# A fused test-time-training layer and channel mix on one core: statistics a step earlier, the value bank freed between the gate mixes, other orders on ScalarE

**Profiler page.** The page is one execution under the profiler, slowest core; times in us unless marked ns, Lnnn a source line. Parts: engine busy times, 40 slices in busy tenths (PEclk is TensorE's granted clock), DMA queues, the critical chain, the costliest instruction groups (busy, mean ns, idle before and its releaser), DMA issues.

```text
span 1200.7 us, 21458 instructions
## 1 busy us (share of the span) xinstructions
PE 1176.4 (98%) x7016; PEld 1027.6 (86%) x7016; DVE 911.1 (76%) x1859; ACT 679.3 (57%) x1466; POOL 579.5 (48%) x629
## 2 busy tenths in 40 slices
PE   6899999999999999999999999999999999999998
PEld 5788888888888888888888888888888888888886
DVE  8867877778877778777778777788777787777874
ACT  7655555654566555556555565555565555655553
POOL 2644455535444545455454545454554445553534
PEclk9999999999999999999999999999999999999999
DMA  5111110111101111101111001111011111011000
GB/s 195 36 44 54 44 54 18 44 52 48 48 20 51 44 52 44 52 17 52 44 52 44 33 37 44 52 44 52 17 52 44 52 44 45 25 44 52 26 35 36
DMA packets 29796, 55.39 MB, mean 46 GB/s; under 512 B 2384, under 2 KB 3024, under 8 KB 29776
## 3 DMA queue, kind: packets, MB, share of 16 engines
q1 hardware_dynamic: 28800, 54.53, 12.5%
q10 hardware_dynamic: 976, 0.60, 0.2%
HBM read 38.35 MB, written 16.78 MB: 46 GB/s over the span
## 4 chain that ended last, share of the span: by engine, by line
PE 72%; DVE 19%; issue 7%; ACT 1%; DVEq 0%; POOL 0%; POOLq 0%; ACTq 0%
PE f_ps L1222 43%; DVE mix L916 8%; PE y_ps L1222 8%; PE s_ps L1460 6%; PE a_ps L1222 4%; DVE act L916 3%; DVE g L1043 3%; PE x_ps L1399 2%; PE f_ps L1256 2%; PE b_ps L1429 2%; DVE xkT_lo L832 2%; DVE ypick L1005 1%; PE a_ps L1394 1%; PE b_ps L1366 1%; PE a_ps L1366 1%
## 5 line engine op out<-in xcount | busy, mean ns | idle before, releaser
L1005 DVE TENSOR_TENSOR ypick<-x_ps,pick 128x256 f32<-128x256 f32 x192 | 80.8, 421 | 210.9 <-PE x_ps L1399 210.8
L419 POOL TENSOR_TENSOR v_lo<-v,v_hi 128x512 fp32r<-128x512 f32 x64 | 82.6, 1291 | 200.7 <-ACT v_hi L528 200.7
L434 POOL TENSOR_TENSOR actT_lo<-act,actT_hi 128x512 fp32r<-128x512 f32 x64 | 92.1, 1440 | 171.5 <-ACT actT_hi L661 170.4
L528 ACT ACTIVATE turn<-a_ps 128x256 f32<-128x256 f32 x192 | 73.1, 381 | 173.7 <-PE a_ps L1394 173.7
L1222 PE MATMUL f_ps<-xkT_hi,wfk_lo 128*128 128x256 f32 x512 | 151.6, 296 | 0.0
L1222 PE MATMUL f_ps<-xkT_lo,wfk_hi 128*128 128x256 f32 x512 | 144.6, 283 | 0.0
L1222 PE MATMUL f_ps<-xkT_hi,wfk_hi 128*128 128x256 f32 x512 | 144.5, 282 | 0.0
L916 DVE SCALAR_TENSOR_TENSOR mix<-xt,rest_mu,mix 128x256 f32<-128x256 f32 x128 | 142.3, 1152 | 0.8 <-ACT mix L528 0.8
L440 POOL TENSOR_TENSOR o<-o,g 128x512 f32<-128x512 f32 x62 | 85.5, 1379 | 98.2 <-DVE o L1056 98.2
L1222 PE MATMUL f_ps<-wr_hi,xrT_lo 128*128 128x512 f32 x256 | 112.6, 440 | 0.0
L1222 PE MATMUL f_ps<-wv_hi,xnT_lo 128*128 128x512 f32 x256 | 108.2, 423 | 4.0 <-DVE g L1043 1.1
(11 more groups left out here) (206 smaller groups left out, 3454.8 us busy)
## 6 DMA issues: line engine op xcount, KB each, us to landing
x_in<-x SPq DMA_DIRECT2D x32, 512.0 KB, 3.3
x_res<-x SPq DMA_DIRECT2D x32, 512.0 KB, 4.1
out<-o SPq DMA_DIRECT2D x64, 256.0 KB, 2.0
stage<-Wv_t SPq DMA_DIRECT2D x2, 512.0 KB, 7.4
g<-Wfk_t SPq DMA_DIRECT2D x2, 512.0 KB, 10.8
x_res<-Wfv_t SPq DMA_DIRECT2D x2, 512.0 KB, 13.8
gate_r<-Wr_t SPq DMA_DIRECT2D x1, 512.0 KB, 11.7
o<-Wr_t SPq DMA_DIRECT2D x1, 512.0 KB, 12.6
```

Source lines behind the costliest of these rows:

```text
L419: nc.gpsimd.tensor_tensor(v[t.par][1][:, j], v32, v[t.par][0][:, j].bitcast(F32), ALU.subtract).then_inc(v_lo, 1)
L434: nc.gpsimd.tensor_tensor(actT[1][:, half], act32[:, half], actT[0][:, half].bitcast(F32), ALU.subtract).then_inc(act_lo, 1)
L528: return nc.scalar.activation(out_, in_, ACT.Copy, **kw)
L1005: V.tensor_tensor(ypick, x_ps[:, 0:C].unsqueeze(1).to_broadcast([P, 2, C]), pick[:, i - 1], ALU.mult).then_inc(picked, 1)
```

**Timings so far.**

| | before |
|---|---|
| median of 3 runs | 1200.86 us |
| the profiled execution's own time | 1202.5 us |
| its span | 1200.7 us |
| PE busy | 1176.4 us, 98% |
| DVE busy | 911.1 us, 76% |
| ACT busy | 679.3 us, 57% |
| POOL busy | 579.5 us, 48% |
| DMA | 46 GB/s |
| PE from 596 to 634 us | 37.88 of 38 us |
| PE in the first 40 us | 26.19 of 40 us |
| PE in the last 41 us | 35.73 of 41 us |

**Reference program.**

```python
xn = layernorm(x)                                   # over the 512 channels
# a linear state W (512 x 64), carried from token to token of a sequence
h = layernorm(xn) * gamma + beta
k, v, q = h @ Wk.T + bk, h @ Wv.T + bv, h @ Wq.T + bq
y_t = W @ q_t;  W = W - 0.01 * (W @ k_t - v_t) k_t^T
s = xn + y
# a channel mix with the token before
xr = mu_r * xn + (1 - mu_r) * xn_prev
xk = mu_k * xn + (1 - mu_k) * xn_prev
f = sigmoid(xr @ Wr.T) * (square(relu(xk @ Wfk.T)) @ Wfv.T)
out = x + s * silu(f)
```

**Patch.** On ScalarE the second gate's high part and the second silu of a tile move to the next step, behind the copy of kq; the second squares move ahead of the key part, the first tanh ahead of the high part of xn. On VectorE the statistics of tile t+2 are taken behind the third pick of step t (the first step takes them at its end) instead of those of t+1 at its start; the second gated mix stands between the two gate mixes; the low part of the state goes behind the fifth pick; and the second half of the key mix is cut in two, around the sixth pick. On TensorE the matmuls that set the state banks to zero are repeated seven times, and twice more behind the first bias product.

```diff
@@ scalar, step
                 if main:
                     kq_copy(t)
+                    gate_high(t, 1)
                 if prev:
+                    silu_mix(p, 1)
                     t_high(p)
...
                     relu(t, 1)
                     turned_blocks(t, 3)
+                    squared(t, 1)
                 if nxt:
                     key_part(n)
+                if main:
+                    turned_blocks(t, 4)
                 if prev:
                     s_high(p, 1)
+                if main:
+                    tanh_r(t, 0)
                 if nxt:
                     xn_high(n)
-                if main:
-                    turned_blocks(t, 4)
-                    squared(t, 1)
-                if nxt:
                     key_high(n, 0)
                 if main:
-                    tanh_r(t, 0)
                     turned_blocks(t, 5)
                     tanh_r(t, 1)
                 if nxt:
                     key_high(n, 1)
                     gate_part(n)
                 if main:
                     turned_blocks(t, 6)
                     silu_mix(t, 0)
                 if nxt:
                     gate_high(n, 0)
-                    gate_high(n, 1)
-                if main:
-                    silu_mix(t, 1)
@@ vector, mixed and key_mix take a list of chunks
-            def mixed(n, m, mu, part, own, made):
+            def mixed(n, m, mu, part, own, made, chunks=None):
                 dve.wait_ge(part, n.nth(1, 1))
-                for c in range(m * HC, (m + 1) * HC):
+                for c in chunks or range(m * HC, (m + 1) * HC):
...
-                last.then_inc(made, 1)
+                if c == (m + 1) * HC - 1:
+                    last.then_inc(made, 1)
@@ vector, step
-                if nxt and not begun:
-                    stats(n)
                 if prev:
                     inverse_done(p)
...
                     xn_rebuilt(p, 1)
+                if ahead and not begun:
+                    stats(t + 2)
                 if main:
                     pick_factors(t, 4)
                 if prev:
-                    s_low(p, 1)
                     y_added(p, 1)
                 if nxt:
                     key_mix(n, 0)
                 if main:
                     pick_factors(t, 5)
+                if prev:
+                    s_low(p, 1)
                 if nxt:
-                    key_mix(n, 1)
+                    key_mix(n, 1, (CC - 2,))
                 if main:
                     pick_factors(t, 6)
                 if nxt:
+                    key_mix(n, 1, (CC - 1,))
                     key_low(n, 0)
                 if main:
                     gated_mix(t, 0)
                 if nxt:
                     key_low(n, 1)
                     gate_mix(n, 0)
+                if main:
+                    gated_mix(t, 1)
+                if nxt:
                     gate_mix(n, 1)
-                if main:
-                    gated_mix(t, 1)
+                if begun:
+                    stats(t + 2)
@@ tensor
+            def zero_states(times):
+                for _ in range(times):
+                    for i in range(2):
+                        nc.tensor.matmul(s_ps[i], s_hi[i][:, 0:P], s_hi[i], start=True, stop=False,
+                                         skip_group_check=True)
             pe.wait_ge(dve_zero, 1)
-            for i in range(2):
-                nc.tensor.matmul(s_ps[i], s_hi[i][:, 0:P], s_hi[i], start=True, stop=False,
-                                 skip_group_check=True)
+            zero_states(7)
             for j in range(J):
                 xn_transposes(Tile(0, 0), j)
             bias_through_beta(0)
+            zero_states(2)
             first_step(Tile(0, 0))
```

More of the change, by code:

```diff
@@ L924, in low, with key_mix @@
                 rest(dst[1][:, part], own[:, part], dst[0][:, part]).then_inc(lo, 1)
-            def key_mix(n, m):
+            def key_mix(n, m, chunks=None):
                 if m == 0:
@@ L930, in key_mix @@
                         dve.wait_ge(rest_done, 1)
-                mixed(n, m, 1, xk_part, mix, xk_mix)
+                mixed(n, m, 1, xk_part, mix, xk_mix, chunks)
             def key_low(n, m):
@@ L1064, in closed, with step @@
                 V.tensor_tensor(o[:, j], xn[:, j], o[:, j], ALU.add).then_inc(o_done, 1)
-            def step(t, main=True, prev=True, nxt=True, begun=False):
+            def step(t, main=True, prev=True, nxt=True, begun=False, ahead=True):
                 p, n = t + -1, t + 1
-                if nxt and not begun:
-                    stats(n)
                 if prev:
@@ L1136, in step @@
                     gate_mix(n, 0)
-                    gate_mix(n, 1)
                 if main:
                     gated_mix(t, 1)
+                if nxt:
+                    gate_mix(n, 1)
+                if begun:
+                    stats(t + 2)
             first = Tile(0, 0)
@@ L1180, in _ @@
                 step(Tile(0, t))
-            with dve.Fori(0, PAIRS) as i:
+            with dve.Fori(0, PAIRS - 1) as i:
                 for b in range(2):
                     step(Tile(i, FIRST + b))
+            for t in range(FIRST + 2 * (PAIRS - 1), NT - 1):
+                step(Tile(0, t), ahead=t + 2 < NT)
             t = Tile(0, NT - 1)
```

**Effect.** Change in run time: -1.8%.

The changed kernel takes 1179.87 us (median of 4 runs, 1179.58 to 1180.78) against 1200.86 us before; the ratio is 0.9823, 95% interval [0.9804, 0.9843]. One of the four runs before took 2337.91 us, in a slow state, and is left out. That is 21 us less, where 9 were forecast and 1184 us was the low end of the range.

The account below looks back on a forecast made before the run. The prediction took PE to bound the loop. From 1200.9 us it subtracted 8 for the seams and 1 for the zero matmuls at the start, giving 1192 us, range 1184 to 1203.

Parts of the forecast that it names:

- PE bounds the loop: Whole loop: PE's matmuls follow each other at their own pace inside a step, with a wait at the seam.
- the wait for the second output of the channel mix (g): Seam between two steps: PE waits 0.40 us for the second g on DVE, which frees the second value bank.
- the only visible hole: PE's timeline: the seam was its only visible hole, 0.85 us where the same matmul rows in mid-stage take 0.45.
- Most of the hole closes: Seam: g before the second gate mix closes 0.3 of 0.4 us over 31 seams, about 8 us.
- The rival named beside it: DVE's mix, stretched by POOL, makes both g 0.5 us later; about 1206 us; no separate chance given.
- Taking the statistics off the seam: DVE: statistics (1.27 us and two aggregates) fit its idle 3.37 us before the fourth pick, at no cost there.
- The place of g: DVE's order: g before the second gate mix could end near 607.2, ahead of PE at about 607.7.
- The low part of the state and the cut key mix are a small burden: DVE: s_low (0.69 us) behind the fifth pick and a mix chunk behind the sixth leave DVE less time there.
- The zero matmuls bring 1 us: Kernel start: first 18 matmuls take 4.60 us against 2.8 at the later rate; zero matmuls may recover 1 us.

**Why the prediction missed.**

**PE bounds the loop, and the wait for the second output of the channel mix (g) costs 0.40 us at each seam between two steps.** Right. The last matmul pair of the step (x_ps) and the second value matmul behind it start 0.85 us apart before and 0.46 after, and with g put back behind both gate mixes PE waits 0.65 us and all of the gain is lost (1200.5 us).

**It was the only visible hole.** This is the step that failed. There were two more, in which PE did not show as idle because the modelled ends of its matmuls overlap: 0.13 us ahead of the inverse's transpose, which waited for the last pick behind the statistics on DVE, and 0.09 us ahead of the channel mix's output, which waited for POOL's low part of the activations (PE starts 0.145 us behind its end in 31 of 32 steps before, and 2.7 us or more in all steps but one after). Setting the starts of every group beside its usual pace, as was done for one place, would have shown them. 0.39 + 0.13 + 0.09 us are 0.61 of the 0.66 us that each of 29 steps gained, 19 us in all. With the seam closed whole (12 us over 31 seams) and the 2.35 us at the start, the kernel would have taken some 1186 us, an estimate from these numbers that lies inside the forecast's range; the two waits taken at nothing (0.22 us a step, 7 us) carry it out.

**Most of the hole closes, 0.3 of 0.4 us, over 31 seams about 8 us.** Too careful: all of it closed. And 31 times 0.3 is 9.3 and not 8, so that 1.3 us were lost in the sum. The rival named beside it, DVE's mixes stretched by POOL until g comes later than before, did not come about. But the way through POOL is there: with ScalarE's order of the squares (of the channel mix's keys) alone put back the kernel takes 1194.6 us, because POOL's low part of the activations then stands ahead of its low part of xn and its output product, and DVE's mix ends 0.3 us behind that product, as it does in the changed kernel too. g then comes 0.34 us later against a margin of about 0.1. The Trainium skill's page "SBUF — State Buffer", section "Who interferes with whom", says that a DVE instruction with two inputs in SBUF contends with a GpSimd instruction that reads SBUF. The trace agrees: in the changed kernel the subtraction xkT_lo, which has both inputs in SBUF, took 1.78 us beside POOL's sum (590.63 us) and 0.69 us for the other half, two microseconds later, beside POOL's tiny statistics.

**Taking the statistics off the seam moves only work that PE does not wait for.** Wrong, and worse in the new order than in the old. Before, it cost 0.13 us; once g stands ahead of the second gate mix, the statistics delay the inverse's pick by 1.4 us, and with them put back the kernel takes 1205.9 us, slower than before the change.

**The place of g is what does it.** The sum was built on that one move. Alone, on the kernel before, it gains nothing (1202.0 us against 1201.2, ratio 1.0002 [0.9992, 1.0011]): ScalarE's copy of the keys and queries (kq) then waits behind the high part of the gate's input and a silu, and the 0.4 us reappear at the key transposes. That copy's move to the front, which the prediction did not price, is needed as well; that it is enough beside g's move was not tried.

**The low part of the state and the cut key mix are a small burden.** They are the price that makes the rest possible. With both put back, ScalarE's new order feeds the state's low part so late that DVE's fifth pick for the inverse comes 2.33 us after PE wants it, and the kernel takes 1283.4 us.

**The zero matmuls bring 1 us.** Mis-sized: with these matmuls alone PE is 2.32 us ahead at the first key transposes and 2.36 a step later; timed, they give 1.4 us (0.2 to 2.5). In the changed kernel the first step brings another 1.1 us, which was not forecast. Nearly all of it is two waits of PE in that step (0.57 us ahead of a coupling at 50.9 us, 0.46 us ahead of the channel mix's output at 51.7 us) that are gone; the granted clock is the same in both kernels there (0.79 in the mean from 38 to 46 us).

The main cause, outright: PE waited three times in every step for 0.61 us together, and the change closes all three at once; over 29 steps that is 18 of the 22.7 us between the two traces. Closing the seam's wait without another one in its place needs several moves together: g ahead of the second gate mix, the statistics off the seam, kq's copy first on ScalarE, the squares early, and the state's low part behind the fifth pick with the key mix cut in two. With one of them put back the kernel takes 1200.5 us (g), 1205.9 (the statistics), 1194.6 (the squares) and 1283.4 (the state's low part and the key mix, together) instead of 1179.9. The copy's part is argued from the trace of the kernel that has g's move alone; it was not put back by itself.

**What to carry to other kernels.**

On an engine that reads 98% busy, compare the distance between starts with the usual pace of the same group, everywhere in one period: waits of 0.1 to 0.4 us don't show as idle, and times 30 they were most of this gain. When a piece is moved to close a wait, follow what then stands ahead of the next consumer on each engine that waits for it; a move that only passes the wait on measures as nothing, and may still be a needed part of a change worth 21 us. Place long work of two inputs on VectorE with an eye on what GpSimd runs at that moment.

**What the runs showed of the hardware.**

The first transposes and kq matmuls of the kernel before ran at little more than half of the later rate (0.21 us between 256-column matmuls, against 0.12), although the profile shows a granted clock of 1.00 for that stretch; with 14 zero matmuls in the 6 us ahead, where there had been 2, they ran at the later rate from the second one on. So the spacing of the matmuls tells the rate there, and not the granted clock that the profile gives. The Trainium skill's page "TensorE: Matmul & The Clock Gate", section "What's actually happening", says that the throttled state is the default and that activity releases it; these two starts agree.

A wait of 2.33 us in PE (from 597.57 to 599.91 us in the kernel with the state's low part put back) was followed by a stretch at the lower of its two levels, 1.2 GHz, with a granted clock of 0.61 in the mean over 4.4 us. A wait at that place comes in every step of that kernel, yet of the 30 steps behind the first only 16 show the fall: 15 of them take 40.1 us and one 40.45, the other 14 take 38.5. So the wait costs 2.6 us each time, against the changed kernel's 35.9, and 1.6 us more in about half of the steps. The waits of 0.8 us at the inverse's transpose (statistics put back) and 0.65 us at the seam (g put back) were followed by no fall: from 50 us to the last step the granted clock of both kernels is 1.00 in the mean.
